# Operand loads behind the stores, a fifth buffer for parts, and a reordered start of the ternary feed-forward

## What was changed

`parts` gets a fifth buffer; `nm`, a small tile of the attention, moves into a part of `full`, and ScalarE waits for GpSimd's last reading of that part before it first writes `nm`. SyncE issues the operand loads of groups 0 and 1 two units later, and those of groups 2 and 3 behind the store of the first late unit. The third threshold (of the down weights) is made at the end of step 0 and no longer in step 1. In the second block TensorE waits for the output weights and for the float16 identity later, ScalarE norms tiles 2 and 3 before it copies tile 0, VectorE copies tile 2 instead of ScalarE, and GpSimd makes the first down tile ternary before the first x2 tile.

```diff
-            PB = 4
+            PB = 5
             parts = sb("parts", [P, PB, 2, L], F16, ph)
...
-            nm = sb("nm", [GH * LT, 2, 2, P], F16, ph)
+            nm = full[0:GH * LT, 1, 0:2 * P].bitcast(F16).rearrange("p (r o t) -> p r o t", r=2, o=2)
...
-                    if n in (FIRST_K + 1, FIRST_K + 3):
-                        c = (n - FIRST_K) // 2
-                        wait_stored(units.index(("q", c, 0)))
-                        wait_stored(FIRST_K + c)
-                        load_operands(sp, 2 * c)
-                        load_operands(sp, 2 * c + 1)
+                    if n == FIRST_K + 3:
+                        wait_stored(units.index(("q", 0, 0)))
+                        wait_stored(FIRST_K)
+                        load_operands(sp, 0)
+                        load_operands(sp, 1)
                 store(EARLY)
+                wait_stored(units.index(("q", 1, 0)))
+                wait_stored(FIRST_K + 1)
+                load_operands(sp, 2)
+                load_operands(sp, 3)
                 store(EARLY + 1)
...
-                        if n == 1 and u == 0:
+                        if n == 0 and u == 5:
                             threshold_sum(2)
...
                             act.wait_ge(a_mT, g + 1)
+                            if g == 0:
+                                act.wait_ge(s_low, unit_place[EARLY + 1] + 1)
...
-                        if n == 1 and u == 0:
+                        if n == 0 and u == 5:
                             threshold(2)
...
-                pe.wait_ge(c_wo, 16)
-                pe.wait_ge(c_ident, 1)
                 turn_attn(0)
                 turn_attn(1)
+                pe.wait_ge(c_wo, 16)
                 for t in range(TT):
                     project(t)
                     if t + 2 < TT:
                         turn_attn(t + 2)
                     if t == TT - 2:
+                        pe.wait_ge(c_ident, 1)
                         turn_x2(0)
...
-                pe.wait_ge(c_x2T, LT - 1)
-                pe.wait_ge(c_x2T_dve, 1)
+                pe.wait_ge(c_x2T, LT - 2)
+                pe.wait_ge(c_x2T_dve, 2)
...
-                norm_x(2, 0, 1)
+                norm_x(2, 0, 2)
                 copy_x2T(0)
-                norm_x(2, 1, 2)
-                copy_x2T(2)
                 copy_x2T(3)
...
                 copy_x2T(1)
+                copy_x2T(2)
...
                 early_up(0)
                 early_up(1)
+                early_down(0)
                 x2_low(0)
                 x2_low(1)
-                early_down(0)
                 x2_low(2)
                 x2_low(3)
```

More of the change, by code:

```diff
@@ L1180, in step @@
                     if b == 1 and k == 0:
-                        pe.wait_ge(c_x2T, LT + 1)
-                        pe.wait_ge(c_x2T_dve, 3)
+                        pe.wait_ge(c_x2T, LT)
+                        pe.wait_ge(c_x2T_dve, 4)
                     if ht is not None:
```

## The program it belongs to

```python
def attn(x, ...):                      # H = 32 heads of 16, causal, L = 512
    q, k, v = (x @ W.T + b for each), split into heads
    att = softmax(where(causal, q @ k.T / 4, -inf))
    return (att @ v) @ Wo.T + bo
def bitlinear(x, w, scale):
    thr = mean(abs(w)) * 0.7
    return x @ (sign(w) * (abs(w) > thr) * scale).T
def ffn(x):                            # hidden 2048
    return bitlinear(silu(bitlinear(x, gate_w, gate_scale)) * bitlinear(x, up_w, up_scale), down_w, down_scale)
x = x + layernorm(attn(layernorm(x)))  # x is 2 x 512 x 512, float32
x = x + layernorm(ffn(layernorm(x)))
```

## Baseline

| | before |
|---|---|
| time, median of 3 runs (lowest to highest) | 464.29 us (462.6 to 464.38) |
| the profiled execution: time, span | 463.89 us, 462.2 us |
| busy in the span: TensorE, VectorE, ScalarE, GpSimd | 412.1, 297.8, 223.9, 171.5 us |
| 67 to 84 us: TensorE busy, granted clock, DMA | 10.69 of 17 us, 0.88, 346 GB/s |
| 84 to 104 us: TensorE busy, granted clock, DMA | 17.02 of 20 us, 0.84, 95 GB/s |
| 116 to 230 us (attention): TensorE busy, granted clock | 107.78 of 114 us, 0.99 |
| 230 to 274 us (output projection, norms): TensorE busy, granted clock | 36.76 of 44 us, 0.93 |

### One profiled run, no edit

The page is one execution under the profiler, slowest core; times in us unless marked ns, Lnnn a source line. Parts: engine busy times, 40 slices in busy tenths (PEclk is TensorE's granted clock), DMA queues, the critical chain, the costliest instruction groups (busy, mean ns, idle before and its releaser), DMA issues. The chain is left out here.

```text
span 462.2 us, 7519 instructions
## 1 busy us (share of the span) xinstructions
PE 412.1 (89%) x2874; PEld 232.6 (50%) x2874; DVE 297.8 (64%) x535; ACT 223.9 (48%) x285; POOL 171.5 (37%) x182
## 2 busy tenths in 40 slices
PE   1999996788999999999789959999999999999990
PEld 1778684553344444443344425555555545555460
DVE  6793894658889898985117836878854583232356
ACT  3478462416778778788612462242362343222212
POOL 4714895224343434343342399656560000000001
PEclk9999999787999999999989979999999999999997
DMA  7996069613111212110781011433200010000002
GB/s 267 405 421 273 2 228 341 196 56 101 40 56 52 59 51 64 44 37 4 248 269 54 0 47 50 128 95 94 69 0 1 0 67 26 0 2 0 1 0 91
DMA packets 32724, 45.47 MB, mean 98 GB/s; under 512 B 4272, under 2 KB 24752, under 8 KB 30768
## 3 DMA queue, kind: packets, MB, share of 16 engines
q1 hardware_dynamic: 32688, 44.99, 28.6%
HBM read 36.46 MB, written 8.39 MB: 97 GB/s over the span
## 5 line engine op out<-in xcount | busy, mean ns | idle before, releaser
L959 DVE TENSOR_REDUCE mx<-pair 128x4 f32<-128x512 f32 (+2 forms) x96 | 97.3, 1044 | 12.1 <-PE pair L636 11.5
L795 ACT ACTIVATE raw<-pair,scale_e 128x1024 f32<-128x1024 f32 x80 | 88.7, 1114 | 24.0 <-PE pair L650 23.7
L515 POOL TENSOR_SCALAR_AFFINE_SELECT raw<-raw 128x512 f32<-128x512 f32 x64 | 39.8, 634 | 73.0 <-ACT raw L795 73.0
L1195 PE MATMUL gate_ps<-x2T,gate_t 128*128 128x512 f16 x256 | 62.5, 388 | 1.9 <-ACT x2T L1235 1.9
L1195 PE MATMUL up_ps<-x2T,up_t 128*128 128x512 f16 x256 | 60.9, 381 | 0.0
L1456 DVE SCALAR_TENSOR_TENSOR hid<-up_ps,us_n,silu 128x512 f32<-128x512 f32 x32 | 24.0, 750 | 57.1 <-PE up_ps L1195 54.2
L1161 PE MATMUL down_ps<-w_sb,hidH 128*128 128x512 f32 x116 | 51.2, 442 | 0.9 <-DVE hidL L1463 0.9
L674 PE MATMUL o_ps<-raw,above 128*32 128x256 f32 (+2 forms) x640 | 48.1, 395 | 4.4 <-POOL raw L515 4.3
L1291 ACT ACTIVATE hidH<-hid 128x512 fp32r<-128x512 f32 x30 | 18.9, 631 | 65.8 <-DVE hid L1456 65.8
L1161 PE MATMUL down_ps<-w_sb,hidL 128*128 128x512 f32 x116 | 46.3, 399 | 0.0
L1548 POOL TENSOR_TENSOR home<-home,v_sb 128x512 f32<-128x512 f32 x1 | 1.5, 1524 | 113.3 <-ACT v_sb L1302 113.3
(11 more groups left out here) (148 smaller groups left out, 624.3 us busy)
## 6 DMA issues: line engine op xcount, KB each, us to landing
u_raw<-in_upT SPq DMA_DIRECT2D x16, 256.0 KB, 3.4
d_raw<-in_downT SPq DMA_DIRECT2D x16, 256.0 KB, 2.9
home<-in_upT SPq DMA_DIRECT2D x3, 1024.0 KB, 21.0
raw<-in_downT SPq DMA_DIRECT2D x3, 1024.0 KB, 8.0
home<-q_parts SPq DMA_DIRECT2D x32, 96.0 KB, 2.5
home<-k_parts SPq DMA_DIRECT2D x32, 96.0 KB, 2.5
v_sb<-in_x SPq DMA_DIRECT2D x8, 256.0 KB, 6.5
raw<-in_gateT SPq DMA_DIRECT2D x2, 1024.0 KB, 11.7
```

What stands on the lines that cost most here:

```text
L515: pool.affine_select(out=tri, in_=tri, compare_op=ALU.is_ge, fill=0.0, base=0, pattern=[[0, GH], [1, P]], channel_multiplier=-1).then_inc( ...
L795: act.activation(probs[:, g % 2, u, :, :], bank_of("exp", g, u)[:, :, :], ACT.Exp, scale=scale_e[:, 0:1]).then_inc(a_exp, 1)
L959: dve.tensor_reduce(maxima[:, :, pairs[0]:pairs[-1] + 1, r], bank_of("max", n, u)[:, :, 0:len(pairs) * w].rearrange("p a (j t) -> p a j t" ...
L1195: mm = pe.matmul(banks[a][:, :], w[:, kt, bass.ds(ht * P, P)], x2T[:, part, kt, b * L:(b + 1) * L], start=kt == 0 and part == 0, stop=kt = ...
```

## Timing with the edit

The kernel now needs 0.92% less time.

| | before | after |
|---|---|---|
| time, median (lowest to highest) of 12 runs each | 464.34 us (462.6 to 467.27) | 460.72 us (456.7 to 463.43) |
| ratio, 95% interval | | 0.9908 (0.9884 to 0.9931), so 4.3 us shorter (3.2 to 5.4) |
| the profiled execution: time, span | 463.89, 462.2 us | 463.43, 461.7 us |
| granted clock over the span | 0.963 | 0.962 |

What follows compares the result with a forecast made beforehand. The prediction took a store holding ScalarE at the end of the projections as the bound; 4.5 + 0.7 + 0.3 + 0.9 = 6.4 us, with perhaps a little less low clock, gave about 457.5 us, range 454.3 to 461.2 us.

Steps and rivals of the forecast that it cites:

- main step: End of the projections: a fifth buffer and loads behind the stores bring the last full earlier, for 4.5 us of gain.
- That a store holds ScalarE: End of the projections: ScalarE idles 5.25 and 2.73 us for stores; without this the last full comes about 5 us earlier.
- That 4.5 us of this are left: First score: operands of group 0 land at about 77 us, so it waits a little and 4.5 us of gain remain.
- The way to the other side: Projections' end: group 0 lands at 83 us or later, low clock lasts longer, about 466.5 us; slower was given 0.04.
- The small terms: Third threshold: TensorE's 1.6 us wait goes, counted 0.7 us; change of blocks: 0.3 us counted of a 1.5 us wait.
- That 0.9 us go before the feed-forward: Before the feed-forward: ScalarE's 1.00 us copy of tile 0 moves behind the norm of tile 3, gaining 0.9 us.
- the hoped-for clock: TensorE after the projections: a shorter pause may spare it a little of the low clock; no size given.

## Looking back

### Why the prediction was right in its range and wrong in its main step

**The main cause of the measured outcome.** The 4.3 us (3.2 to 5.4) come from two places, and the runs can't tell which gives more. With the second block's changes alone (the later waits of TensorE, ScalarE's and GpSimd's new order before the feed-forward) the kernel took 3.1 us less (1.4 to 4.7), and the stretch from the last output projection to the first gate matmul fell from 7.13 to 4.65 us. With the first block's alone (fifth buffer, loads behind the stores, earlier third threshold) it took 2.4 us less (0.7 to 4.0). The fifth buffer alone gave 3.9 us (2.6 to 5.3), and the changed kernel loses part of that again, because its operand loads now stand behind the stores: with those loads put back and all else as changed it took 457.12 us, 7.2 us under before (5.1 to 9.3), and moving the loads alone changed nothing measurable (0.9985, 0.9954 to 1.0016). The loads now land too late: TensorE stands 4.85 us for them behind the projections, where with the loads put back its first score follows at once. In the trace of the changed kernel the gains by place are 1.0 us at the end of the projections, 0.6 at the third threshold, 0.4 at the change of blocks and 2.2 before the feed-forward, 4.2 in all.

**That a store holds ScalarE, and that with a fifth buffer, and with no operand loads between the stores, VectorE's last writing of `full` ahead of the attention comes some 5 us earlier: right.** ScalarE's waits for stores of 9.3 us in all became one of 0.56 us. The last full ended 7.0 us after the projections (82.82 against 75.80) and now ends 1.7 us after them (79.18 against 77.52). Both edits have a part in it: with the fifth buffer alone it ended 3.4 us after them, with the loads moved alone 4.5. But the longest wait, of 5.25 us, was for a store issued ahead of all sixteen operand loads, so these did not hold it.

**That 4.5 us of this are left since the operands of group 0 land at about 77 us: this step failed.** TensorE's first score in the changed kernel stood at 82.37 us, 4.85 us after the projections (1.7 us of that date is the later start of this execution), and the third score was only 1.0 us earlier against the projections' end than before; with the first block's changes alone it was 1.8 us. The four loads of group 0 were issued at 73.4 to 74.8 us and took 6.6 us in the median to land, so that 77 us would have left 2 to 4 us for it. The kernel before had shown the long landing already: its sixteen operand loads of this stretch took 6.3 to 7.5 us. Three loads of 1 MB of weights and four k stores were issued in the nine microseconds ahead of them. With a single one of these 1 MB loads moved behind the operand loads, the landing fell to 3.9 us and TensorE's wait from 4.8 to 1.75, which shows that a good part of their landing was waiting behind that load. The Trainium skill says on its page "DMA: Bandwidth & Descriptors", under Queues, rings and completion order, that on each engine descriptors are consumed in ring order. I take it from that that a load pays in full for the 1 MB ahead of it, and the 2.7 us measured for 1 MB agree.

**The way to the other side (group 0 lands at 83 us or later, TensorE waits for it as long as it did for full, 466.5 us): half right.** The wait for full did turn into a wait for operands. They came by 82.4 us, which is 80.7 without the 1.7 us by which this execution ran late. The kernel was not slower, as the old wait of 6.3 us was longer than the new one of 4.8.

**The small terms: about right in size.** For the third threshold, made earlier so that TensorE's wait of 1.6 us for it goes, 0.7 us had been counted. From the end of the second late projection to the start of the third it is 3.40 us before (92.92 to 96.32) and 2.80 after (92.84 to 95.64), so 0.6. The wait did not go: it is 1.3 us and still put down to the threshold, which VectorE now makes ahead of its maxima. At the change of blocks 0.3 had been counted, and TensorE's wait went from 1.5 to 1.1 us.

**That 0.9 us go before the feed-forward, as ScalarE's 1.00 us copy of tile 0 moves behind the norm of tile 3: mis-sized, it was 2.2.** From the start of the fourth output projection to the first gate matmul it takes 26.35 or 26.36 us in all four traces with the second block as before, and 24.19 to 24.23 in all four with its changes. The order of ScalarE's norm and copy gave what was said: from VectorE's nmr to the end of the last low half it was 5.01 us before (266.52 to 271.53) and 4.11 after (268.00 to 272.11). What had been missed is, first, VectorE's chain of small operations ahead of it. From its first rtmp (262.15 and 264.47 us) to the end of nmr it took 4.37 us before and 3.53 after, 0.8 less. VectorE and GpSimd in the kernel before, timeline of 262 to 268.7 us:
```profile
262.91 0.16 DVE L123 TENSOR_TENSOR rtmp<-rstd,rtmp 128x2 f32<-128x2 f32 x1
...
263.14 1.15 POOL L1529 TENSOR_TENSOR xh<-v_sb,xh 128x512 f16<-128x512 f32 x1 [0.69 <-ACT xh L1257]
263.30 1.00 DVE L125 SCALAR_TENSOR_TENSOR rstd<-rtmp,rstd 128x2 f32<-128x2 f32 x1
264.27 1.56 POOL L1501 TENSOR_SCALAR below<-d_raw,nthr 128x512 bf16<-128x512 f32 x1
264.34 0.63 DVE L123 TENSOR_TENSOR rtmp<-rstd,rtmp 128x2 f32<-128x2 f32 x1
265.00 0.16 DVE L124 SCALAR_TENSOR_TENSOR rtmp<-rtmp,rstd 128x2 f32<-128x2 f32 x1
...
265.81 1.57 POOL L1502 TENSOR_SCALAR w_sb<-d_raw,thr 128x512 fp32r<-128x512 f32 x1
265.98 0.54 DVE L1370 SCALAR_TENSOR_TENSOR nmr<-mv,rstd 128x2 f32<-128x2 f32 x1
```
An operation on 128 x 2 elements that takes 0.16 us when GpSimd rests took 1.00, 0.63 and 0.54 us beside a GpSimd operation that had just begun. With the down tile made earlier, in GpSimd's pause, only the one beside the low half is left; it took 1.01 us. The Trainium skill's page "GPSIMD Engine Reference", Specifications, has the SBUF interface as shared with VectorE, with contention for VectorE's instructions of two SBUF inputs. The three long ones are of that kind and so agree; but the one of 0.16 us at 265.00 lies fully inside a GpSimd operation too, so the wait is not had by each. That the port is the cause is argued from this timing, not shown: no run took the shared input away.

Missed too was the clock, 0.4 us: the last turn before the gate took 1.04 us at a granted clock of 0.50 before and 0.62 us at 1.00 after. It did so in all four traces with the second block as before (1.03 to 1.04) and in all four with its changes (0.62), so this belongs to the change; TensorE stood 2.75 and 1.16 us ahead of the two last turns before, and 0.89 and 0.74 after.

The moved down tile has a price too, which the forecast left out. GpSimd now works on it from 247.60 to 251.99 us, beside VectorE's same chain of small operations for an earlier pair of tiles. That chain took 248.56 - 245.48 = 3.08 us before and 252.00 - 247.80 = 4.20 after; ScalarE norms behind it, copies the turned tile later, and TensorE waits for this copy. Its fifth output projection starts 4.38 us after its fourth, where all four traces with the second block as before have 3.87: 0.5 us lost, already counted in the 2.2.

**The sum.** 457.5 us was forecast and 460.72 measured: 3.5 us too much at the projections, 1.3 too little before the feed-forward, and nothing of the hoped-for clock. That the time still fell inside 454.3 to 461.2 us, near its end, is in part luck: two errors of opposite sign. The granted clock of the changed kernel's executions (median 0.962) was that of before (0.963).

### What to carry to other kernels

A transfer that something waits for also pays for what stands ahead of it in the same queue: here 1 MB less ahead of a 96 KB load let it land 2.7 us earlier. Read the landing time of the same kind of load from the stretch where it will stand (6.3 to 7.5 us in the kernel before), and not from a quiet one. When a wait is removed by a buffer, try the buffer alone before reordering the transfers as well; here the buffer alone gained 3.9 us, and the changed kernel gained another 1.8 us at an equal clock (3.6 in the medians) when the reordering was undone. Small work on one engine can be moved into a pause of its own to shorten a chain on another engine, even where no semaphore joins the two; look also at what it now runs beside, which cost 0.5 us here.

### What the runs showed of the hardware that had not been expected

**The granted clock moves the time more than most of these edits.** TensorE runs at 2.4 GHz or at half of that, and one projection unit of twelve matmuls took 3.00 us at a granted clock of 1.00 and 5.46 at 0.50, within one execution of the kernel with one raw load moved (the units at 96.43 and at 88.17 us). Over 43 executions of the kernel before the mean granted clock went from 0.956 to 0.974, and a straight line through them gives 3.4 us less for each 0.01 of it. Brought to the clock of before (0.963) by that slope, the kernels stand as follows (the last one lies outside the range that the line was drawn from). The correction also takes away what an edit gains by meeting less of the low level, as at the last turn before the gate:

| kernel | mean clock | mean time at 0.963, against before |
|---|---|---|
| changed kernel | 0.965 | -3.4 us |
| second block's changes alone | 0.967 | -1.9 us |
| first block's changes alone | 0.965 | -1.9 us |
| fifth buffer alone | 0.967 | -2.7 us |
| loads behind the stores alone | 0.964 | -0.8 us |
| changed kernel, loads where they were | 0.969 | -5.2 us |
| changed kernel, one raw load behind the operands | 0.981 | -3.9 us |

The two halves add up (1.9 + 1.9 against 3.4), and the raw load's 10.3 us shrink to 3.9, so some 6 us of it are clock.

**Where the clock was low.** The granted clock of the changed kernel's profiled execution, in stretches of 10 us (length; busy us and count of TensorE, its weight loads, VectorE, ScalarE and GpSimd; granted clock; DMA share; GB/s):
```profile
104.00:114.00 10.00, 7.90 (x76) 3.72 (x78) 8.10 (x10) 6.56 (x8) 5.13 (x8) 0.78 0.32 100
114.00:124.00 10.00, 9.78 (x103) 3.55 (x95) 6.25 (x8) 6.11 (x8) 2.63 (x6) 0.71 0.15 42
124.00:134.00 10.00, 9.78 (x132) 4.18 (x132) 9.17 (x13) 8.06 (x10) 3.12 (x6) 1.00 0.23 63
```
It was low for part of 82 to 124 us, full from 124 to 224 us and 0.83 in the two slices behind that. Behind 4.85 us without a matmul the first scores of the changed kernel took 0.66 us where they take 0.39 at the full level; with one raw load moved they took 0.39 behind 1.75 us, and the unit behind the wait of 4.60 us took the 5.46. The executions differ in how long. Why the kernel with one raw load moved kept the high level more often, though its TensorE waits 4.60 us for a full, was not found: the one execution with a trace was, at 0.973, the lowest of its five, so what the others did is not seen, and this stays open.
